# Attention and recurrent stage of a perceiver layer: two blocks with a barrier between them, or one block with the second stage's preparation inside the first

## The diff under test

Attention and the recurrent stage become one block. The small buffers of the recurrent stage (W_in in its raw, high and low parts, group 0 of the convolution and the gate, the transposed inputs) get memory on the other side of SBUF, apart from attention's, so that they live at the same time.

- SyncE issues the recurrent stage's weight loads first, then attention's loads.
- In attention steps 0 to 3, ScalarE and GpSimd each split one quarter of W_in per step (before: two halves on ScalarE and VectorE, behind the barrier).
- In step 60 the deviation of token tiles 0 to 27 is computed, with a square root on ScalarE between its two copies of probabilities; step 61 takes the exponential's table back. In steps 61 to 63 VectorE normalises group 0. The deviation of tiles 28 to 31 follows at recurrent group 1.
- In step 63, TensorE transposes group 0 between attention's last two sets of transposes and does the first projection behind them; two more projections stand before attention's last output product.
- VectorE's statistics for the next-to-last tile move behind the loop.
- In every attention step VectorE's copy of the first key unit now stands before the reciprocal of half 1, not after it.
- Four steps are written out at each end of attention's loop, instead of two.

The diff, cut to its core and without the lines that only changed their indentation:

```diff
 # one block
+            rec = recurrent(nc, a, c, Mem(nc, rctx, "rec"), Mem(nc, early, "rec"), at["S"])
+            block = rctx.enter_context(nc.Block())
+            def _(sp):
+                rec["weights_in"](sp)
+                at["sp"](sp)
+            def _(pe):
+                at["pe"](pe, rec)
+                rec["pe"](pe)
...
 # pe_step
             pe_transposes(pe, n, 0)
...
+        if final:
+            rec["transposes"](pe, 0)
             pe_transposes(pe, n, 1)
+        if final:
+            rec["x_product"](pe, 0, 0)
...
             for b in range(2):
                 pe_av(pe, PAIRS - 1, 1, b)
+        rec["x_product"](pe, 0, 1)
+        rec["z_product"](pe, 0, 0)
             pe_out(pe, NT - 1)
 # act_step
             if k_next:
                 act_ctx(act, n + 1, 1 - par)
+        if isinstance(n, int) and n < 4:
+            rec["weight_high"](act, n)
+        if isinstance(n, int) and n == PAIRS - 3:
+            act.wait_ge(rec["S"]["sd_ready"], 1)
+            nc.scalar.activation(warm[:, :], c["sd"][:, 0:1], ACT.Exp, scale=0.0)
             act_exp(act, n, 0, (0, 1, 2, 3))
...
             act_pT(act, n, 0)
+        if isinstance(n, int) and n == PAIRS - 4:
+            rec["deviation"](act, 0)
+        if isinstance(n, int) and n == PAIRS - 1:
+            rec["high"](act, 0)
             act_pT(act, n, 1)
 # program_pool
             for b in range(2):
                 pool_q(pool, 0, b)
+        rec["clear"](pool)
...
+        for n in range(4):
+            pool_step(pool, n, n % 2)
+            rec["weight_low"](pool, n)
 # dve_step
             dve_mask_max(dve, n, 1, (2,))
-            dve_inv(dve, n, 1, 0)
-            if k_next:
+        if not final:
                 dve_k(dve, n + 1)
+        dve_inv(dve, n, 1, 0)
             dve_mask_max(dve, n, 1, (3,))
...
+        if isinstance(n, int) and n == PAIRS - 4:
+            rec["tap_bias"](dve)
+            ch.sync()
+            rec["variance"](dve, 0)
+        if isinstance(n, int) and n == PAIRS - 3:
+            rec["inverse"](dve, 0)
+            rec["normalise"](dve, 0, (0,))
+        if isinstance(n, int) and n == PAIRS - 2:
+            rec["normalise"](dve, 0, (1, 2))
+        if final:
+            rec["normalise"](dve, 0, (3,))
             dve_p_last(dve, n)
             dve_pT(dve, n, 0)
...
+        if final:
+            rec["low"](dve, 0)
             dve_pT(dve, n, 1)
 # behind attention's steps
             dve_p_blk(dve, PAIRS - 1, 1)
-            dve_x(dve, NT - 1)
+        rec["normalise"](dve, 1)
+        for t in (NT - 2, NT - 1):
+            if t == NT - 1:
+                dve_x(dve, t)
             for part in range(3):
-                dve_stats(dve, ch, NT - 1, part)
+                dve_stats(dve, ch, t, part)
 # the recurrent stage's own programs
-            rstd_act(act)
-            for i in range(CH):
-                act.wait_ge(w_in[i], 16)
-                nc.scalar.activation(c["wih"][:, i, :], w_raw[:, i, :], ACT.Copy).then_inc(w_high, 1)
-            high(0)
             for g in range(NB):
+            if g == 1:
+                deviation(act, 1)
                 inputs(g, (g - HB) * 8 - 5)
...
-            rstd_dve(dve)
-            normalise(0)
-            for i in range(CH):
-                dve.wait_ge(w_high, i + 1)
-                nc.vector.tensor_tensor(c["wil"][:, i, :], w_raw[:, i, :], c["wih"][:, i, :].bitcast(F32),
-                                        ALU.subtract).then_inc(w_low, 1)
-            low(0)
-            normalise(1)
+        variance(dve, 1)
             for g in range(NB):
                 convolution(g)
+            if g == 1:
+                inverse(dve, 1)
```

More of the change, by code:

```diff
@@ L92, in sb, with right @@
         return self.ctx.enter_context(self.nc.sbuf_tensor(f"{self.tag}_{name}", shape, dt))
+    def right(self, name, shape, dt=F32):
+        return self.ctx.enter_context(self.nc.sbuf_tensor(f"{self.tag}_{name}", shape, dt, side="right"))
     def ps(self, name, shape=(P, 512)):
@@ L845, in _ @@
             for part in range(3):
-                dve_stats(dve, ch, NT - 1, part)
+                dve_stats(dve, ch, before, part)
+        if isinstance(n, int) and n == PAIRS - 4:
+            rec["tap_bias"](dve)
             ch.sync()
+            rec["variance"](dve, 0)
[4 more added lines that the diff above has]
+            rec["normalise"](dve, 0, (1, 2))
@@ new lines, in dve_step, with program_dve @@
+        if final:
+            rec["normalise"](dve, 0, (3,))
+        dve_p_last(dve, n)
+        dve_pT(dve, n, 0)
+        if tile is not None:
+            dve_x(dve, tile)
+        if final:
+            rec["low"](dve, 0)
+        dve_pT(dve, n, 1)
+    def program_dve(dve, rec):
+        ch = Chain(dve, S["dve_chain"])
+        dve_k(dve, 0)
+        for n in range(4):
+            dve_step(dve, ch, n, n % 2)
+        per = 2 + 3
+        first = ch.n - per
+        with dve.Fori(1, PAIRS // 2 - 3) as j:
+            ch.at(j * per + first)
+            turn[0] = j
+            dve_step(dve, ch, j * 2 + 2, 0)
+            dve_step(dve, ch, j * 2 + 3, 1)
+            assert ch.n == per
+        ch.at(first + per * (PAIRS // 2 - 3))
+        for n in range(PAIRS - 4, PAIRS):
+            dve_step(dve, ch, n, n % 2, rec)
+        dve_o(dve, ch, PAIRS - 1, 1)
+        dve_p_blk(dve, PAIRS - 1, 1)
+        rec["normalise"](dve, 1)
+        for t in (NT - 2, NT - 1):
+            if t == NT - 1:
+                dve_x(dve, t)
+            for part in range(3):
+                dve_stats(dve, ch, t, part)
+        ch.sync()
@@ L850 @@
+    return {"S": S, "sp": program_sp, "pe": program_pe, "act": program_act, "pool": program_pool, "dve": program_dve}
 HALF = 2
@@ new lines, in recurrent_early @@
+def recurrent_early(c, m):
+    c["xT"] = [[m.right(f"xT{k}{i}", [P, CH, BLK], F32R) for k in ("h", "l")] for i in range(2)]
+    c["xn"] = m.right("xn", [P, TPB * DM])
+    c["xpad"] = [m.right(f"xpad{i}", [P, BPB, SEQ + TAPS - 1]) for i in range(2)]
+    c["conv0"], c["gate0"] = m.right("conv0", [P, ECH, BLK]), m.right("gate0", [P, ECH, BLK])
+    for name, shape, dt in (
+            ("A", [P, ECH, 32], F32), ("C_T", [P, EI], F32), ("w_out", [P, ECH, DM], F32),
+            ("cols", [P, 32], F32), ("b_out", [P, DM], F32), ("tap_bias", [P, ECH], F32),
+            ("ve", [P, NT], F32), ("sd", [P, NT], F32),
+            ("wih", [P, CH, 2 * EI], F32R), ("wil", [P, CH, 2 * EI], F32R)):
+        c[name] = m.right(name, shape, dt)
@@ L1710, in build, with _ @@
             front(nc, a, c)
-            attention(nc, a, c)
+            early = ctx.enter_context(ExitStack())
+            recurrent_early(c, Mem(nc, early, "r"))
+            with ExitStack() as tctx:
+                at = attention(nc, a, c, Mem(nc, tctx, "at"), Mem(nc, early, "at"))
         with ExitStack() as rctx:
-            mr = Mem(nc, rctx, "r")
-            for name, shape, dt in (
-                    ("A", [P, ECH, 32], F32), ("C_T", [P, EI], F32), ("w_out", [P, ECH, DM], F32),
-                    ("cols", [P, 32], F32), ("b_out", [P, DM], F32),
-                    ("wih", [P, CH, 2 * EI], F32R), ("wil", [P, CH, 2 * EI], F32R)):
-                c[name] = mr.sb(name, shape, dt)
-            recurrent(nc, a, c)
+            rec = recurrent(nc, a, c, Mem(nc, rctx, "rec"), Mem(nc, early, "rec"), at["S"])
+            block = rctx.enter_context(nc.Block())
+            @block.sync
+            def _(sp):
+                rec["weights_in"](sp)
+                at["sp"](sp)
+            @block.tensor
+            def _(pe):
+                at["pe"](pe, rec)
+                rec["pe"](pe)
+            @block.scalar
+            def _(act):
+                at["act"](act, rec)
+                rec["act"](act)
+            @block.gpsimd
+            def _(pool):
+                at["pool"](pool, rec)
+                rec["pool"](pool)
+            @block.vector
+            def _(dve):
+                at["dve"](dve, rec)
+                rec["dve"](dve)
+        early.close()
         with ExitStack() as ectx:
```

1323 lines of the change are left out of this document (665 added, 658 removed).

## What the kernel has to compute

```python
x = x + xattn(layernorm(x), ctx, ctx, mask)      # 16 heads, 257 keys
x = x + recurrent(layernorm(x))
x = x + moe(layernorm(x))                        # 16 experts and a shared one

def recurrent(x):                                # E = 512, state 16
    xp, z = split(x @ W_in + b_in)               # W_in is 256 x 1024
    xc = conv1d(xp, conv_w) + conv_b             # depthwise, 4 taps along the tokens
    h_t = tanh(xc_t @ A + h_{t-1})
    y_t = h_t @ C.T + Dp * xc_t
    return (sigmoid(z) * y) @ W_out + b_out
```

## Where the time went without the edit

| | us |
|---|---|
| median of three runs | 1598.49 (1596.61 to 1598.88) |
| the profiled execution's own time | 1600.35 |
| its span | 1598.6 |
| PE busy | 1531.4 (96%) |
| DVE busy | 1107.7 (69%) |
| ACT busy | 817.5 (51%) |
| POOL busy | 728.3 (46%) |

### One profiled run, no edit

The page is one execution under the profiler, slowest core; times in us unless marked ns, Lnnn a source line. Parts: engine busy times, 40 slices in busy tenths (PEclk is TensorE's granted clock), DMA queues, the critical chain, the costliest instruction groups (busy, mean ns, idle before and its releaser), DMA issues. The chain is left out here.

```text
span 1598.6 us, 46738 instructions
## 1 busy us (share of the span) xinstructions
PE 1531.4 (96%) x15440; PEld 1325.7 (83%) x15440; DVE 1107.7 (69%) x3822; ACT 817.5 (51%) x2005; POOL 728.3 (46%) x729
## 2 busy tenths in 40 slices
PE   6899999999999999999699897979999999999998
PEld 5788888888888888888488686868888888888887
DVE  7477777777777777777598794497555555565555
ACT  4666666766667666666377504632233333333332
POOL 2266666666666666666311453232332323333332
PEclk9999999999999999999799898999999999999999
DMA  5221111111111112110100001000000000000003
GB/s 178 72 57 43 56 46 52 54 43 56 54 45 54 44 54 56 43 54 30 50 1 1 1 2 31 11 10 1 20 10 20 10 10 10 10 20 10 0 0 105
DMA packets 38991, 56.93 MB, mean 36 GB/s; under 512 B 5728, under 2 KB 20064, under 8 KB 38944
## 3 DMA queue, kind: packets, MB, share of 16 engines
q1 hardware_dynamic: 37136, 54.88, 11.5%
q10 hardware_dynamic: 1808, 1.45, 0.3%
HBM read 50.02 MB, written 6.29 MB: 35 GB/s over the span
## 5 line engine op out<-in xcount | busy, mean ns | idle before, releaser
L629 ACT ACTIVATE at_prob<-at_prob,at_least 128x257 f32<-128x257 f32 x512 | 257.0, 503 | 167.2 <-DVE at_least L731 167.2
L1500 POOL TENSOR_TENSOR ex_h_lo<-ex_h,ex_h_hi 128x512 fp32r<-128x512 f32 x128 | 168.7, 1318 | 380.1 <-ACT ex_h_hi L1432 380.1
L668 POOL TENSOR_TENSOR at_prob<-at_prob,at_inv 128x514 f32<-128x514 f32 x256 | 264.5, 1044 | 113.4 <-DVE at_inv L739 113.3
L1566 DVE SCALAR_TENSOR_TENSOR g_x_tok<-ex_yp,e_weight,g_x_tok 128x256 f32 (+1 forms) x512 | 211.8, 477 | 103.5 <-PE ex_yp L82 103.3
L662 POOL TENSOR_TENSOR c_ctx_lo<-c_ctx_raw,c_ctx_hi 128x1028 fp32r<-128x1028 f32 x63 | 151.1, 2399 | 133.3 <-ACT c_ctx_hi L621 133.3
L731 DVE CUSTOM_DVE_ANT_0 at_prob<-at_sc,c_mask_add 128x257 f32<-128x257 f32 x512 | 198.7, 422 | 0.0
L1432 ACT ACTIVATE ex_h_hi<-ex_h 128x512 fp32r<-128x512 f32 x128 | 80.8, 632 | 189.5 <-DVE ex_h L1559 189.5
L80 PE MATMUL at_pj<-c_wh,c_ctx_hi 128*128 128x256 f32 x512 | 163.1, 319 | 0.0
L80 PE MATMUL ex_yp<-ex_w_hi,ex_h_hi 128*128 128x256 f32 x544 | 154.4, 284 | 3.6 <-issue 2.7
L82 PE MATMUL ex_yp<-ex_w_lo,ex_h_hi 128*128 128x256 f32 x544 | 154.0, 283 | 0.0
L81 PE MATMUL ex_yp<-ex_w_hi,ex_h_lo 128*128 128x256 f32 x544 | 154.0, 283 | 0.0
(11 more groups left out here) (249 smaller groups left out, 3924.4 us busy)
## 6 DMA issues: line engine op xcount, KB each, us to landing
c_ctx_raw<-in_ctxT SPq DMA_DIRECT2D x64, 514.0 KB, 3.9
e_w_raw<-in_w_exp SPq DMA_DIRECT2D x17, 384.0 KB, 3.0
g_x_tok<-in_x SPq DMA_DIRECT2D x8, 512.0 KB, 10.7
out<-g_x_tok SPq DMA_DIRECT2D x8, 512.0 KB, 2.9
vw<-f_vw_sb SPq DMA_DIRECT2D x32, 64.0 KB, 1.7
at_vw<-vw SPq DMA_DIRECT2D x128, 16.0 KB, 1.6
rec_conv<-in_W_in SPq DMA_DIRECT2D x2, 512.0 KB, 4.2
r_w_out<-in_W_out SPq DMA_DIRECT2D x1, 512.0 KB, 3.9
```

Of the source, the lines that this page charges most:

```text
L629: nc.scalar.activation(prob[:, b, g, :], prob[:, b, g, :], ACT.Exp, bias=least[b][:, g:g + 1], scale=-1.0, accum_out=total[b][:, g:g + 1]) ...
L668: nc.gpsimd.tensor_tensor(prob[:, b, 2 * h:2 * h + 2, :], prob[:, b, 2 * h:2 * h + 2, :], inv[b][:, 2 * h:2 * h + 2].unsqueeze(2).to_broad ...
L1500: nc.gpsimd.tensor_tensor(h_lo[slot][:, :], h[ipar][:, :], h_hi[slot][:, :].bitcast(F32), ALU.subtract).then_inc(S["h_lo_ready"], 1)
L1566: last = nc.vector.scalar_tensor_tensor(out=xt, in0=yp[ipar][:, t, :], scalar=c["weight"][:, bass.ds(ti, 1), bass.ds(e, 1)].rearrange("p a ...
```

## Timing with the edit

The kernel now needs 0.96% less time.

The kernel after takes 1583.08 us (median of four runs, 1580.36 to 1585.15) against 1598.57 us before (the three runs given above and one more): a ratio of 0.9904 with a 95% interval of 0.989 to 0.9919, or 15.5 us less. On a second chip the same kernel took 1584.15 us against 1600.85 us there, a ratio of 0.9897 (0.9879 to 0.9914), or 16.7 us less.

The account below looks back on a forecast made before the run. It took TensorE as idle at the seam and TensorE and VectorE as nearly full further on. A seam gain of 11 to 16 us, less 2 us costs, plus 1 us key copy, made about 13 us: 1585.5 us, between 1579 and 1592.

Parts of the forecast that it names:

- The seam's idle leaves the path: Between attention and the recurrent stage: barrier, table load, deviation, normalisation, weight loads and splits leave the path; TensorE gains some 16 us.
- Attention's last tile was to come 3 to 5 us later: At attention's end: VectorE's split of about 1.3 us before its last copy delays the end by some 3 to 5 us.
- Of the gain at the seam, a part between VectorE's and TensorE's was to stay, 11 to 16 us: Behind the seam both engines are nearly full, so between VectorE's 11 to 12 us and TensorE's 16 us stays.
- The costs, 2 us: Two table loads on ScalarE and small waits in steps 0 to 3 and 60 to 63 cost 2 us together.
- The moved key copy: In attention's steps: moved before the reciprocal, it fits in a 0.47 us wait and saves 1 us of TensorE's 6.6.
- The way to the other side: In 63 attention steps the moved key copy delays reciprocal and transposes by 0.35 us each: 22 us lost, about 1608 us.

## Review

### Why the prediction was right, and where its sum was not

The prediction was 1585.5 us, between 1579 and 1592; the kernel took 1583.08 us, 15.5 us less than before. Two things made it faster, and each gives its part without the other. TensorE no longer stands idle between attention and the recurrent stage: put alone, with attention's instruction order as it was, this took the kernel from 1600.69 to 1590.22 us. And VectorE's key copy now stands before a reciprocal in each attention step: put alone into the kernel before, this took it from 1600.69 to 1592.52 us.

- *The seam's idle leaves the path.* The prediction held that the barrier, the deviation, the normalisation and the weight work fill some 20 us in which TensorE is busy for 7.73 us at a granted clock of 0.64, and that all of it can go. That was right. In the kernel after, TensorE is busy for 18.83 of the 20 us at 1.00. The first projection was to come at 776 us and the first convolution near 787. They came at 769.16 and 779.08; with the 7.3 us by which attention itself ended sooner, that is 776.5 and 786.4 on the old scale. Attention's last tile was to come 3 to 5 us later for the work put ahead of it, and came 3.3 us later against attention's last softmax (10.31 against 6.97 us).

- *Of the gain at the seam, a part between VectorE's and TensorE's was to stay, 11 to 16 us.* Also right, at its lower end. On the old scale TensorE's first projection comes 17.9 us sooner and VectorE's first convolution 12.4, and what stays is about VectorE's gain: from attention's last softmax (the multiplication that gathers its last column) to the first work of the experts it is 208.73 us before and 196.10 after, 12.6 us less. Against a trace that differs from before only by the key copy (207.40) it is 11.3 us less; in that one the last output product ahead of the barrier ran at a granted clock of 1.00 and not 0.50 (1.10 us in place of 2.04). Little of this is the barrier's own cost: VectorE's first instruction behind it started 0.54 us after its last one ahead of it. What went is the work that had to follow it. The two lines of the kernel before:

```profile
781.98 0.36 DVE L108 TENSOR_SCALAR rec_ve<-g_mv 128x32 f32<-128x32 f32 x1 [0.54 <-PEq L416]
...
790.64 1.09 ACT L1000 ACTIVATE rec_xTh<-rec_yp 128x512 fp32r<-128x512 f32 x2 [1.82 <-DMA r_b_out<-in_b_out]
```

  With the weights done early but group 0 (the first 512 tokens) prepared behind the last tile, the same stretch was 203.08 us and the kernel took 1590.04 us; with group 0 prepared in the last steps but W_in split behind them, it was 205.00 us and the kernel took 1589.83 us. So either half of the preparation, left on the path, takes back 7.0 and 8.9 us in those traces, and 5 to 6 us of the time (10.7 and 10.9 us gained in place of 15.5 to 16.7), though the intervals of the times still touch. The second line above shows one more thing on the path before: the split of group 0 on ScalarE waited until 790.64 us for the last of the weight loads. No run put back the loads alone or the barrier alone, so their shares are not told apart.

- *The costs, 2 us, were too many.* The prediction counted table loads on ScalarE and waits in the first and last steps. Against the kernel with the key copy moved and nothing else, the steps from 0 to 3 take the same (32.08 and 32.07 us) and those from 59 to 63 take 0.3 us more (43.54 and 43.24). ScalarE's timeline in step 60, around the square root:

```profile
732.21 0.60 ACT L640 ACTIVATE at_pT<-at_sc 128x512 f32<-128x512 f32 x1
732.83 1.28 ACT L1054 ACT_TABLE_LOAD   x1
734.13 0.23 ACT L1054 ACTIVATE r_sd<-r_ve 128x28 f32<-128x28 f32 x1
734.38 0.60 ACT L640 ACTIVATE at_pT<-at_sc 128x512 f32<-128x512 f32 x1
```

  The table and the square root take little but ScalarE's slack there. The second square root's table, loaded in the recurrent stage, was not looked at by itself: its cost is inside the 12.6 us. The Trainium skill, page "ScalarE: Activation LUTs", section "What ACT_TABLE_LOAD costs", gives 1283 ns for the load and about 1380 ns of drain with it, some 2.66 us a switch. The load agrees (1.28 us); of the drain this trace shows nothing, since the load starts 0.02 us behind the copy ahead of it and the square root 0.02 us behind the load.

- *The moved key copy was mis-sized: 1 us counted, 7.3 us measured.* This is the step of the sum that failed. The prediction said that the copy fits in a wait of 0.47 us a time, taking the mean of 104 waits of reciprocals for exponentials (48.9 us), and that it may save part of TensorE's 6.6 us behind the normalisation. The waits were those of other reciprocals: the total is 50.0 us in the kernel after, and the reciprocal that the copy passed had started right behind the mask ahead of it (at 417.01 us behind one of 416.64 to 417.06). What the order changed is the step from the third mask to the fourth, 1.01 us before and 0.83 after. That brings the last exponential, the last reciprocal and the last normalisation forward by some 0.18 us, and TensorE's last transposes had been waiting for just those. Nearly all of the 6.6 us went (0.3 us left), and that is the gain: an attention step takes 11.06 us before and 10.93 after (from step 20 to step 58, 420.17 and 415.38 us over 38 steps), 0.126 us less, which makes 6.7 us over the 53 steps in which those 6.6 us were counted, and 7.3 us at the last step. The way to the other side, that the copy delays the chain by 0.35 us a step and the kernel takes 1608 us, did not occur; the copy alone gave 8.2 us.

- *Why the time is still close.* Both mis-sized terms err to the same side, so they do not cancel: the copy gave some 6 us more than was counted, and the costs came out smaller, while the seam gave somewhat less than the 14 us or so that the sum put in for it. The traces put the two parts at 11.3 to 12.6 and 7.3 us, 18.6 to 19.9 together, and the medians of the two parts alone make 18.7; but with both the medians differ by only 15.5 us on one chip and 16.7 on another. Of the 20.0 us between the first two traces, 4.5 are the choice of executions (one 1.8 us above its median, the other 2.7 below). The 2 to 3 us between the parts and the whole are within the intervals and were not explained. So the mechanism at the seam was right, but that 13 us less came so near to 15.5 is in part luck: one term was off by 6 us.

What stays open is why single executions of the kernel after differ by up to 5 us. Filling TensorE's waits at the seam with idle matmuls did not narrow it (1580.46 to 1584.47 us). Two of its traces differ by 2.0 us ahead of attention's first softmax, of which 1.6 us are transfers that began later and took longer (6.85 against 5.59 us). In the kernel with the instruction order put back, the lower clock at the seam went with 3.0 us more up to the experts, so the clock there can be another source; no trace of a longer execution of the kernel after shows it.

### What to carry to other kernels

Where an engine idles between two stages, ask which chain of small dependent steps starts at the first stage's last result: everything that does not need that result can be put into the slack of the steps ahead, and the first stage's own tail (here one output product) can be covered with the second stage's first products. Both halves were needed here: the chain that is left on the path decides, whichever it is.

In a stage that TensorE bounds, take a row in which TensorE waits for another engine at its full size as what may be gained (here 6.6 us fell to 0.3): follow that chain back to the engine that orders it, and see whether an instruction that nobody waits for stands in it. A mean wait over a group says nothing of one instruction of the group; look at that instruction in one step of the timeline.

### What the runs showed of the hardware that was not expected

- A reciprocal of two columns on VectorE is 0.17 us long, but what follows it matters: the key copy, which reads TensorE's result, started 0.23 us after its start, a mask 0.09 us after it. Reading TensorE's result is not the reason by itself, since in the same step of the kernel before another such instruction started 0.08 us after a reciprocal (414.19 and 414.27 us). The cause was not looked into.
- A wait of 2.46 us of TensorE at the seam was followed by a granted clock of 0.50 with the instruction order put back (transposes 1.97 us), of 0.65 over the next 2 us with W_in split late (1.57 us), and of 1.00 in both traces of the kernel after (1.09 us). The Trainium skill, page "TensorE: Matmul & The Clock Gate", section "Part 1: The HAM clock gate", says that how much of a kernel runs at the lower clock varies from run to run with the phase at its start. A pair of traces with the same code up to there agrees: behind waits of 3.36 and 3.34 us at the barrier ahead of attention, the granted clock over the next 8 us was 0.79 in one and 0.66 in the other.
